# A graph attention layer on one core: the node table's blocks dealt anew to the rounds

## The chip, the cores and the metric

The kernel runs on one core of a Trainium2 chip. The metric is device time in microseconds (us), the median of several executions of the whole kernel. A profiled execution is a separate one; its own time and its span (first to last instruction) are given where they are used.

## The reference, cut to what matters

100,000 nodes with 128 features, 50,000 edges sorted by `dst`, 4 heads of 32 features:

```python
h = (x @ W_node).reshape(N, H, F)
score = s_src[src] + s_dst[dst] + s_edge        # s_dst = einsum(h, a_dst)
score = where(score >= 0, score, 0.2 * score)
alpha = segment_softmax(score, dst)
agg = segment_sum(alpha[..., None] * h[src], dst)
out = agg / maximum(deg, 1)
y = layernorm(x + out)                          # over the 128 features
```

## The kernel before, in words

**Tiles and groups.** The 50,000 edges are 391 tiles of 128, in groups of 32 tiles, and 16 pairs of tiles to a group. Each tile's source rows of x are gathered from DRAM by GpSimd with one indirect DMA (`gather`, L528) into `ring`. TensorE transposes them together with the edge features (`turn`, L718 and L719), ScalarE copies the result (L903), TensorE multiplies by the weights (`project`, L746 and L753), ScalarE copies that back (L918, L919). DVE then makes the softmax of a group in steps that alternate with TensorE's short transposes (`softmax_turn`). Weighted messages are transposed (`expand`, L792 and L795), summed along the sorted edges with a DVE scan (L1333) and transposed back (`back`, L803). The result z is put by GpSimd into the DRAM array y at the last edge of each destination.

**The node table.** The score needs s_dst of each edge's destination. For the first three groups (96 tiles) GpSimd gathers the destination's row of x as well (`gather_own`, L533), and `turn_own` (L728) and L751 project it. From the fourth group on the score is looked up in a table over all nodes. That table is made from x in 196 blocks of 512 nodes, called quads in the code: SyncE loads two blocks at a time into one of four buffers `x_buf` (L446), TensorE turns a block with four transposes (`q_turn`, L633), ScalarE copies it (L954), and TensorE multiplies it by a small weight, eight recorded matmuls (`q_dot`, L644). A load waits until the block pair four loads earlier has been turned. The whole table must be there before the first lookup.

**The rounds.** Blocks 0 to 9 are done in the early stage, between index computations on DVE that TensorE helps with (`early_0` to `early_extras`). Then come four rounds of 16 slots. Round i turns and projects group i, a pair of tiles in each slot; it makes the softmax of group i-1 and the scans of group i-2. Every slot also does its share of node blocks, as `ROUND_QUADS` and `QUADS` deal them: half of them before `expand`, half after. The order on TensorE and ScalarE is written out by hand and each runs it in order, so that an operation which waits holds up all that follows.

**What else hangs on the slots.** ScalarE issues ten copies of 5.12 MB each (L987), which together copy x to y in DRAM: at every second slot of the first round and at the first and third slots of the second. SyncE loads the edge features for 16 tiles at a time (`load_edges`, L462, 2,048 runs of 256 bytes). Their place among the loads of x is computed from the slot in which a block is dealt (`SLOT_OF`, L485), and each also waits for a number of turned pairs (L460).

**GpSimd.** It gathers for 96 tiles, source and destination (192 gathers). Then it waits for all ten copies (L547), and puts z tile by tile: 96 plain puts (L552), and 295 that add to y (L556). After each eight puts it waits for the eight before them to land, and gathers 16 tiles more at first, 8 later.

**After the rounds.** Sixteen slots look up what the table gives for the fourth group and for the extra windows (`spread`, `look_up`), together with the scans of the third group. The main stage runs groups five to thirteen. The last stage is the layer norm: SyncE loads 25 chunks of y (L507) when their puts have landed, DVE and ScalarE normalize, and ScalarE issues the store to the output (L1052).

Of the kernel before, what the change touches and what calls it, by code (L numbers as in the profile page):

```python
# [17 lines left out]
def gnn_residual_layernorm(nc, x, src, dst, edge_attr, w_node, w_edge, attn, out):  # L18
# [13 lines left out]
    NS = -(-N // (4 * P))  # L32
# [50 lines left out]
    def own_cell(t):  # L83
        return own_block(t // PB) * PB + t % PB

    FIRST = 10
    ROUND_QUADS = (40, 52, 52, NS - 154)
    QUADS = []
    for a, n in zip((10, 50, 102, 154), ROUND_QUADS):
        for s in range(16):  # L90
            QUADS.append(list(range(a + n * s // 16, a + n * (s + 1) // 16)))
    SLOT_OF = {n: i for i, q in enumerate(QUADS) for n in q}
    assert len(SLOT_OF) == NS - FIRST

    with ExitStack() as ctx:
# [265 lines left out]
        for h in range(H):  # L361
            a, b = h * GT, (h + 1) * GT
# [206 lines left out]
        def _(pe):  # L569
            def early_0():  # L570
                pe.wait_ge(src0_rows, 1)
                pe.transpose(mix[0][:, 0:P], rows_f[:, 0, 0, :], ident[:])
                pe.transpose(mix[0][:, P:2 * P], dst_f[:, 0, :], ident[:]).then_inc(src0_cols, 1)

            def early_ends():
                pe.wait_ge(end_dve, 1)
                for b in range(NB):
                    mm = pe.transpose(stage[0:1, b * P:(b + 1) * P], end_max[:, b, P:P + 1], ident[:])
                mm.then_inc(end_pe, 1)

            def early_carry():
                pe.wait_ge(end_dve, 2)
                for b in range(NB):
                    mm = pe.transpose(mix[0][:, b:b + 1], end_row[:, b * P:(b + 1) * P], ident[0:1, 0:1])
                mm.then_inc(end_pe, 1)

            def early_columns():
                pe.wait_ge(cols_dve, 1)
                for n, (k, bank) in enumerate(((0, mix[0]), (3, stage), (4, mix[0]), (1, stage), (2, mix[0]))):
                    if n == 2:  # L590
                        pe.wait_ge(src_ready, 2)
                    if n == 3:
                        pe.wait_ge(lo_ready, 1)
                    if n == 4:
                        pe.wait_ge(hi_ready, 1)
                    for b in range(NB):
                        mm = pe.transpose(bank[:, b * P:(b + 1) * P], rows_f[:, k, b, :], ident[:])
                    mm.then_inc(cols_pe, 1)

            def early_spans():  # L600
                pe.wait_ge(ext_dve, 1)
                pe.matmul(stage[:, 0:ET], ident[:, 0:1].to_broadcast([P, P]), hi_col, start=True, stop=True)
                pe.matmul(mix[0][:, 0:ET - 1], ident[:, P - 1:P].to_broadcast([P, P]), hi_col[:, 0:ET - 1],
                          start=True, stop=True)
                pe.matmul(mix[0][:, ET - 1:ET], ident[:, LAST - 1:LAST].to_broadcast([P, P]), hi_col[:, ET - 1:ET],
                          start=True, stop=True).then_inc(ext_pe, 1)

            def early_hots():
                pe.wait_ge(ext_dve, 2)
                for b in range(NB):  # L610
                    n = min(P, ET - b * P)
                    mm = pe.transpose(mix[0][0:n, b * P:b * P + NX], put_extra[:, b * P:b * P + n], ident[0:NX, 0:NX])
                mm.then_inc(ext_pe, 1)

            def early_extras():
                pe.wait_ge(ext_dve, 3)
                for k, c in ((3, 0), (4, P)):
                    for b in range(NB):
                        n = min(P, ET - b * P)
                        pe.matmul(stage[:, c:c + NX], rows_f[0:n, k, b, :], hot_t[0:n, b, 0:NX],  # L620
                                  start=(b == 0), stop=(b == NB - 1))
                pe.matmul(stage[:, 2 * P:2 * P + NX], ones[0:NX, :], b_diag[0:NX, 0:NX], start=True, stop=True)
                pe.transpose(stage[0:1, 3 * P:3 * P + NL], need_col[0:NL, :], ident[0:NL, 0:NL]).then_inc(ext_pe, 1)

            def q_turn(n):
                c = n // 2
                if n % 2 == 0:
                    pe.wait_ge(x_in[c % XB], 16 * (c // XB + 1) + (16 if n + 2 == NS else 0))
                if n >= 2:
                    pe.wait_ge(q_xT, n - 1)  # L630
                rows = TAIL if n == NS - 1 else P
                for u in range(4):
                    ins = pe.transpose(q_bank[n % 2][:, u * P:u * P + rows],  # L633
                                       x_buf[0:rows, c % XB, 4 * (n % 2) + u, :], ident[0:rows, 0:rows])
                ins.then_inc(q_turned, 1)

            def q_dot(n):
                pe.wait_ge(q_xT, n + 1)
                if n % QG == 0 and n:
                    pe.wait_ge(q_out, n // QG)  # L640
                rows = TAIL if n == NS - 1 else P
                for u in range(4):
                    a = (n % QG * 4 + u) * H
                    ins = pe.matmul(q_psum[0:rows, a:a + WQ], q_work[n % 2][:, u * P:u * P + rows], w_wide[:],  # L644
                                    start=True, stop=True)
                ins.then_inc(q_mm, 1)

            def q_quads(quads):
                for n in quads:
                    q_turn(n)  # L650
                    if n == 0:
                        pe.wait_ge(w_ready, 1)
                    else:
                        q_dot(n - 1)
                    if n == NS - 1:
                        q_dot(n)
# [150 lines left out]

            pe.wait_ge(pool_id, 1)
            early_0()
            q_quads([0, 1])  # L810
            early_ends()
            q_quads([2])
            early_carry()
            q_quads([3])
            early_columns()
            q_quads([4, 5])
            early_spans()
            q_quads([6, 7])
            early_hots()
            q_quads([8, 9])  # L820
            early_extras()
            for i in range(KG + 1):
                a, s_, b = i, i - 1, i - 2
# [43 lines left out]
            for i in range(KG + 1, NG + 2):  # L867
                a, s_, b = i, i - 1, i - 2
# [25 lines left out]
        def _(act):  # L894
# [74 lines left out]
            def q_quads(quads):  # L969
                for n in quads:  # L970
                    q_copy(n)
                    if n % QG == 0 and n:
                        q_store(n // QG - 1)
                    if n == NS - 1:
                        q_store(NQO - 1)

            piece = N // 10
            q_quads(range(FIRST))
            for i in range(KG + 1):
# [480 lines left out]
```

## Time and profile before

| | us |
|---|---|
| runs of the kernel before | 1605.4, 1599.36, 1601.9 (median 1601.9) |
| profiled execution, its own time | 1596.84 |
| its span | 1595.0 |
| TensorE matmul busy | 984.9 (62%) |
| GpSimd busy | 1032.3 (65%) |
| DVE busy | 759.1 (48%) |
| ScalarE busy | 752.9 (47%) |
| mean granted TensorE clock | 0.809 of full speed |

No engine is busy for much more than six tenths of the span, so the shares say little; the stages have different limits. The slices (the span in 40 parts of 39.9 us, one digit for tenths busy) show where each engine is full. The waits say who was waited for, and the chain says which work, followed back from the end, set the time. DMA queue 1 carries what SyncE issues, queue 10 what ScalarE issues (up to 276 us, the copies), and queue 0 what GpSimd issues.

### The profile page before, as it was taken

The page shows a single profiled execution, that of the slowest core. Times are in us where ns is not written, and L with a number is a line of the kernel's source. Part 1 is how long each engine was busy: PE and PEld are TensorE (multiplying, and loading weights), DVE is VectorE, ACT ScalarE, POOL GpSimd, SP SyncE. Part 2 cuts the span into 40 slices and gives each one's busy share as a digit, 9 for nine tenths or more (in the row PEclk, how much of TensorE's full clock was granted, in tenths as well). Part 3 has the DMA queues.
Part 4 walks back from the last instruction along what each step waited for, and adds up shares of the span by engine and source line. Part 5 has one row for each costly group of instructions (what it writes and reads, how often), then busy time and mean ns, then how long its engine had stood idle before and what let it go on. Part 6 is the DMA issues. An engine that isn't in the chain of part 4 may idle for free.

```text
span 1595.0 us, 23048 instructions
## 1 busy us (share of the span) xinstructions
PE 984.9 (62%) x7371; PEld 873.7 (55%) x7371; DVE 759.1 (48%) x2436; ACT 752.9 (47%) x2211; POOL 1032.3 (65%) x892
## 2 busy tenths in 40 slices
PE   5655443999999977788889889989875000000000
PEld 4655443999999855577777777777653000000000
DVE  6200000013234455446666666656666878777720
ACT  1222221545555400034555556556544988777821
POOL 7777771002577777777788878888888876786000
PEclk9877676999999999999999999989955555555555
DMA  7899998445666411123334334335456999999810
GB/s 203 306 342 342 314 341 282 149 144 161 185 191 204 113 54 52 52 67 59 73 54 72 53 58 67 57 55 111 38 88 141 277 373 382 369 377 354 315 68 35
DMA packets 149198, 278.20 MB, mean 174 GB/s; under 512 B 67220, under 2 KB 107704, under 8 KB 142032
## 3 DMA queue, kind: packets, MB, share of 16 engines
q1 hardware_dynamic: 83476, 116.75, 22.3%
q0 software_dynamic: 61136, 57.60, 20.8%
q10 hardware_dynamic: 4470, 102.40, 16.7%
q8 instruction: 62, 1.02, 0.3%
q14 instruction: 54, 0.44, 0.1%
HBM read 199.85 MB, written 128.02 MB: 206 GB/s over the span
## 4 chain that ended last, share of the span: by engine, by line
PE 48%; DMA 25%; DVE 15%; ACT 5%; issue 4%; SPq 1%; DVEq 0%; ACTq 0%
DMA x_buf<-in_x_dram 11%; PE proj L644 9%; PE turned L659 6%; PE look L695 4%; DMA x_buf<-y 4%; PE mix L792 4%; PE proj L746 4%; DVE st L1404 4%; PE mix L795 3%; PE look L633 2%; DMA out_dram<-x_buf 2%; PE mix L633 2%; PE look L675 2%; PE turned L718 2%; DVE work L1209 2%
## 5 line engine op out<-in xcount | busy, mean ns | idle before, releaser
L556 POOL DMA_INDIRECT y<-ring,put_col x295 | 464.6, 1575 | 115.6 <-issue 91.3
L528 POOL DMA_INDIRECT ring<-in_x_dram,src_col x391 | 378.5, 968 | 121.4 <-issue 118.9
L644 PE MATMUL proj<-w_wide,s_add 128*128 128x96 f32 x1568 | 214.4, 283 | 0.5 <-ACT looked L962 0.5
L552 POOL DMA_INDIRECT y<-ring,put_col x96 | 93.9, 978 | 174.2 <-DVE ring L1343 149.5
L644 PEld LDWEIGHTS proj<-w_wide,s_add 128*128 128x128 f32 x1568 | 202.7, 202 | 1.8 <-issue 1.1
L1333 DVE TENSOR_TENSOR_SCAN work<-decays,work,mix 128x256 f32<-128x256 f32 x195 | 143.9, 738 | 87.3 <-ACT decays L933 80.2
L659 PE MATMUL turned<-ident 128*128 128x384 f32 x394 | 170.5, 516 | 0.0
L932 ACT ACTIVATE decays<-wm 128x2 f32<-128x2 f32 x196 | 40.3, 205 | 234.1 <-PE mix L795 233.1
L954 ACT ACTIVATE s_add<-look 128x512 f32<-128x512 f32 x98 | 58.6, 598 | 182.5 <-PE look L633 182.5
L903 ACT ACTIVATE work<-turned 128x384 f32<-128x384 f32 x195 | 95.6, 490 | 98.4 <-PE turned L719 93.1
L633 PE MATMUL look<-ident,x_buf 128*128 128x128 f32 x392 | 63.2, 287 | 122.0 <-DMA x_buf<-in_x_dram 122.0
L1209 DVE TENSOR_SCALAR work<-look,p_f 128x256 f32<-128x256 f32 x132 | 63.5, 481 | 147.9 <-PE look L675 145.5
L792 PE MATMUL mix<-ident,wm 128*128 128x128 f32 x391 | 87.3, 308 | 70.2 <-DVE ring L1321 32.9
L746 PE MATMUL proj<-w_all,work 128*128 128x132 f32 x782 | 125.3, 284 | 0.0
L941 ACT ACTIVATE ring<-mix,inv_deg 128x128 f32<-128x128 f32 x295 | 92.2, 363 | 67.6 <-PE mix L803 66.7
L1040 ACT ACTIVATE ring<-ring,nbias,rstd 128x128 f32<-128x128 f32 x300 | 117.8, 479 | 5.0 <-ACT ring L1040 2.5
L918 ACT ACTIVATE ring<-proj 128x256 f32<-128x256 f32 x196 | 75.0, 383 | 92.5 <-PE proj L753 81.8
L633 PEld LDWEIGHTS look<-ident,x_buf 128*128 128x128 f32 x392 | 48.6, 151 | 123.3 <-DMA x_buf<-in_x_dram 123.2
L533 POOL DMA_INDIRECT ring<-in_x_dram,dst_col x96 | 93.0, 969 | 29.3 <-issue 29.3
L746 PEld LDWEIGHTS proj<-w_all,work 128*128 128x128 f32 x782 | 106.4, 196 | 0.2
L695 PE MATMUL look<-looked,work 128*128 x656 | 93.8, 266 | 13.4 <-issue 10.2
L695 PEld LDWEIGHTS look<-looked,work 128*128 128x128 f32 x656 | 88.0, 195 | 21.4 <-issue 21.3
(257 smaller groups left out, 2128.4 us busy)
## 6 DMA issues: line engine op xcount, KB each, us to landing
y<-in_x_dram ACTq DMA_DIRECT2D x10, 5000.0 KB, 21.6
x_buf<-in_x_dram SPq DMA_DIRECT2D x97, 512.0 KB
ring<-y SPq DMA_DIRECT2D x12, 2048.0 KB, 13.0
out_dram<-ring ACTq DMA_DIRECT2D x12, 2048.0 KB, 13.6
ef<-in_edge_attr_dram SPq DMA_DIRECT2D x24, 512.0 KB
x_buf<-y SPq DMA_DIRECT2D x6, 2048.0 KB
looked<-y SPq DMA_DIRECT2D x6, 2048.0 KB, 12.8
out_dram<-x_buf ACTq DMA_DIRECT2D x6, 2048.0 KB
```

The source lines that it names most:

```text
L528: nc.gpsimd.indirect_dma_start(ring[:, cell(t), :], None, x, bass.IndirectOffsetOnAxis(ap=src_col[:, t:t + 1], axis=0)).then_inc(got[cell( ...
L556: nc.gpsimd.indirect_dma_start(y, bass.IndirectOffsetOnAxis(ap=put_col[:, t:t + 1], axis=0), ring[:, cell(t), :], None, compute_op=ALU.add ...
L633: ins = pe.transpose(q_bank[n % 2][:, u * P:u * P + rows], x_buf[0:rows, c % XB, 4 * (n % 2) + u, :], ident[0:rows, 0:rows])
L644: ins = pe.matmul(q_psum[0:rows, a:a + WQ], q_work[n % 2][:, u * P:u * P + rows], w_wide[:], start=True, stop=True)
L659: pe.matmul(bank[:, 0:3 * P].rearrange("p (k e) -> p k e", k=3), ident[:], ident[:].unsqueeze(1).to_broadcast([P, 3, P]), start=True, stop ...
L695: ins = pe.matmul(look_at(o)[:, a:a + WIN * H], lo_hot[j % 2][:, u * P:(u + 1) * P], q_all[:, bass.ds(base, WIN), :].rearrange("p k h -> p ...
L746: pe.matmul(bank[:, u * HW:(u + 1) * HW], xT[b][:, u * P:(u + 1) * P], w_all[:], start=(u == 0), stop=False, skip_group_check=True)
L792: pe.transpose(bank[:, (2 + u) * P:(3 + u) * P], wm[g % 2][:, RR + 2 * m + u:RR + 2 * m + u + 1].to_broadcast([P, P]), ident[:])
L903: act.activation(xT[b], bank[:, 0:3 * P], ACT.Copy).then_inc(xT_full, 1)
L1040: act.activation(row, row, ACT.Identity, scale=rstd[b][0:n, r:r + 1], bias=nbias[b][0:n, r:r + 1]).then_inc(norm_act, 1)
L1209: dve.tensor_scalar(lo_hot[j % 2][:, 0:n * P], spread_at(j)[:, 0:n * P], p_f[:], None, ALU.is_equal).then_inc(hot_full, 1)
L1333: dve.tensor_tensor_scan(zT[b][:, 0:n * P], decay[b][:, 0:n * P], mix_of(k)[:, 0:n * P], initial, ALU.mult, ALU.add).then_inc(scan_full, 1)
```

## The change

It deals the 196 blocks anew. Before, 10 blocks were done in the early stage and 40, 52, 52 and 42 in the four rounds; now it is 4 and then 12, 18, 26 and 136. The blocks in the early stage stand between other steps of it than before.

```diff
-    FIRST = 10
-    ROUND_QUADS = (40, 52, 52, NS - 154)
+    FIRST = 4
+    ROUND_QUADS = (12, 18, 26, NS - 60)
     QUADS = []
-    for a, n in zip((10, 50, 102, 154), ROUND_QUADS):
+    for a, n in zip((4, 16, 34, 60), ROUND_QUADS):
         for s in range(16):
             QUADS.append(list(range(a + n * s // 16, a + n * (s + 1) // 16)))
...
             early_0()
-            q_quads([0, 1])
+            q_quads([0])
             early_ends()
+            q_quads([1])
+            early_carry()
+            early_columns()
             q_quads([2])
-            early_carry()
+            early_spans()
             q_quads([3])
-            early_columns()
-            q_quads([4, 5])
-            early_spans()
-            q_quads([6, 7])
             early_hots()
-            q_quads([8, 9])
             early_extras()
```

## Rows read from the trace of the kernel before

**Rows 1.** The page's slices, 40 of 39.9 us: tenths busy.

```profile
PE   5655443999999977788889889989875000000000
POOL 7777771002577777777788878888888876786000
DMA  7899998445666411123334334335456999999810
```

**Rows 2.** Windows of the span, all engines (two answers).

```profile
core 0: us, PE busy (x) PEld busy (x) DVE busy (x) ACT busy (x) POOL busy (x), PEclk, DMA share, GB/s
52.00:276.00 224.00, 108.23 (x873) 106.80 (x871) 3.95 (x17) 50.23 (x125) 149.77 (x158) 0.73 0.99 333
276.00:547.00 271.00, 270.53 (x2446) 269.02 (x2446) 75.86 (x200) 145.05 (x377) 115.84 (x120) 0.99 0.56 167
...
700.00:1200.00 500.00, 436.73 (x3093) 368.05 (x3092) 316.44 (x757) 271.46 (x950) 404.61 (x314) 0.93 0.40 66
```

**Rows 3.** Lines 719 and 633 up to 276 us: min/median/max ns, first and last start.

```profile
L719 PE MATMUL turned<-ident,ef x19: 272/273/273, 52.5 to 242.6; 128*128 128x128 f32 x19
...
L633 PE MATMUL look<-ident,x_buf x120: 272/273/476, 11.0 to 273.0; 128*128 128x128 f32 x120
...
L633 PE MATMUL mix<-ident,x_buf x116: 272/273/476, 11.9 to 244.5; 128*128 128x128 f32 x116
```

**Rows 4.** The chain from 276 to 547 us, shares by line.

```profile
by line: PE proj L644 44.2%; PE look L633 11.1%; PE mix L633 10.9%; PE proj L746 7.8%; PE turned L718 4.0%; PE proj L751 3.9%; PE proj L753 3.3%; PE mix L803 3.1%; PE mix L795 2.6%; PE mix L792 2.6%; PE turned L728 2.4%; PE turned L719 1.8%
```

**Rows 5.** The chain from 40 to 300 us: start, length, what.

```profile
43.65 0.91 PE mix L612 x4
...
49.46 2.29 PE stage L620 x16
...
54.72 30.99 DMA x_buf<-in_x_dram
...
138.03 42.12 DMA x_buf<-in_x_dram
```

**Rows 6.** DMA queues from 146 to 166, 126 to 132, 135 to 140 us.

```profile
q10 hardware_dynamic: 113, 6.21, 91.3%
q0 software_dynamic: 113, 0.26, 5.3%
q1 hardware_dynamic: 48, 0.01, 0.3%
...
q0 software_dynamic: 478, 0.99, 55.2%
q1 hardware_dynamic: 478, 0.92, 43.8%
...
q1 hardware_dynamic: 1862, 1.15, 85.8%
```

**Rows 7.** Line 987, the copies; and ScalarE's activation for block 6.

```profile
L987 ACTq DMA_DIRECT2D y<-in_x_dram x10: 497/498/622, 48.0 to 242.4; - x10
...
36.40 0.60 ACT L954 ACTIVATE s_add<-look 128x512 f32<-128x512 f32 x1 [2.61 <-PE look L633]
```

**Rows 8.** Line 528 from 20 to 275 us, tiles 5 to 95.

```profile
L528 POOL DMA_INDIRECT ring<-in_x_dram,src_col x91: 947/952/1492, 19.2 to 247.4; - x91
```

**Rows 9.** GpSimd's waits, 300 to 412 and 412 to 1280 us: total, times, longest.

```profile
POOL y L552 <- DVE ring L1343: 142.1, 7, 117.2
...
POOL y L552 <- DVE ring L1343: 7.4, 8, 5.3
```

**Rows 10.** GpSimd in order of time from 717 to 746 us.

```profile
741.26 1.64 POOL L556 DMA_INDIRECT y<-ring,put_col  x1 [0.30 <-issue]
```

**Rows 11.** SyncE's queue, waits from 1230 us on: total, times, longest.

```profile
SPq L505 <- DMA out_dram<-ring: 114.7, 10, 15.1
```

## The prediction

> **What bounds the kernel now.** I read the page's slices first [rows 1]. DMA is near its limit from the second to the sixth slice (to about 276 us), while TensorE falls to three and four tenths; then TensorE is full to about 547 us; GpSimd stands still in between and is the busiest engine afterwards. The windows put numbers on it [rows 2]: from 52 to 276 us DMA is 0.99 busy at 333 GB/s and TensorE works 108 of 224 us; from 276 to 547 us TensorE works 270.5 of 271 us.
>
> Next, how far the work is at 276 us [rows 3]: 19 slots of the rounds have had their turn (L719) and 59 of the 196 node blocks theirs (236 transposes of L633, four to a block). So 45 slots and 137 blocks are left for the full stretch. The chain of that stretch, by line, gives their price [rows 4]: L644 and L633 are 66.2% of 271 us, 179 us, or 1.31 us a block; L746, L751, L753, L718, L728 and L719 are 23.2%, 63 us, or 1.4 us a slot; L792, L795 and L803 are 8.3%.
>
> The chain before 276 us consists of five waits for a load of x_buf, of 31 to 42 us, with short work between them; two of the five stand in [rows 5]. What holds those loads is seen in the DMA queues [rows 6]. While a copy x to y is under way (146 to 166 us), queue 10 moves 6.21 MB in 20 us, and the gathers on queue 0 get just as many packets as queue 10 does, 113, which is 0.26 MB or four gathers of 64 KB: one in 5 us. GpSimd issues one in 1.27 us (tiles 5 to 95 between 19.2 and 247.4 us, two gathers a tile [rows 8]). When no copy is under way (126 to 132 us) they get 0.99 MB in 6 us, a gather in 0.4 us. A copy's packet is large (6.21 MB over 113) and takes its turn on one of 16 engines for 16 x 20 / 113 = 2.8 us; a load's packet is 2 KB. So a block load of 512 KB, some 270 packets, needs 48 us beside copies, and an edge load with its 2,048 runs of 256 bytes can hardly move: it went through in the gap before a copy started (1,862 packets from 135 to 140 us). One copy of 5.12 MB takes 5.12/6.21 x 20 = 16.5 us.
>
> The kernel before issues its ten copies from 48.0 to 242.4 us [rows 7], two between two waits for loads: the waits ration the copies, and each gap lets loads and gathers catch up.
>
> After the rounds GpSimd's queue runs nearly without a gap: 142 us of waiting for z before 412 us, 7.4 us after it [rows 9], and the first accumulating put goes out at 741.3 us right behind a gather [rows 10]. But the last stage does not wait for it: SP's waits after 1230 us are for stores that free a buffer, led by 114.7 us [rows 11]. So the end follows TensorE: what moves the end of the fourth round moves the end of the kernel by as much.
>
> **The change, part by part.** No block, copy, gather or slot is added or removed. What moves is order. Blocks 4 to 9 leave the early stage (6 x 1.31 us, beside the DVE chain that sets its length); the rounds get 12, 18, 26 and 136 blocks instead of 40, 52, 52 and 42. The copies stay tied to slots: eight at the even slots of the first round, two in the second. SP's edge loads stay tied to slots too, so they now come after fewer x loads.
>
> First copy: ScalarE issues it after block 3's activation instead of block 9's. Block 3 now stands where block 6 stood, so that is at about 37 us [rows 7] instead of 48. The rounds start at about 49 instead of 52.5 us, as blocks 8 and 9 leave the space between L612 and L620 [rows 5] and DVE then sets the pace. Slots 0 and 1 hold one block, so the second copy goes out at about 58 us. By then tile 20 or so is gathered (95 less 190 us over 2.54 us a tile [rows 8]), so slots 2 to 9 find their data and pass at 3 to 5 us each, and the third to sixth copies are issued by 85 us. There the copies pile up, where the kernel before had two at a time. From now on a gather takes 5 us and a slot needs four: slots 10 to 13 last until about 140 us, slots 14 and 15 until about 175 to 180 us, and TensorE has little else to do, for a slot has 0.75 blocks. Copies two to eight end at 58 + 7 x 16.5 = 174 us; the ninth is issued at the first slot of the second round, some 8 us later, and ends at 58 + 8 x 16.5 + 8 = 198 us. Slot 16 needs the edge load of tiles 32 to 47, queued behind three block loads: by then it has had about half of its packets, and the other half at 478 to 1,862 packets in 5 or 6 us [rows 6], beside the gathers, takes about 11 us. TensorE is full from about 209 us on.
>
> At 209 us only 16 slots and 16 blocks are done, against 19 and 60 at 276 us before. To the 271 us of [rows 2] come 44 blocks x 1.31 = 58 us and 3 slots x 1.5 = 4 us, and I add 10 us: 3 for the half clock after idling (the granted clock is 0.73 up to 276 us [rows 2]), 6 for the tenth copy, issued two slots later, which holds the next edge load back, 1 for the third round. The fourth round then ends at 209 + 271 + 62 + 10 = 552 us, against 547: **5 us later**. Nothing is gained, as the 67 us by which TensorE starts its full stretch sooner are paid with the blocks that it used to do between the waits.
>
> GpSimd starts its puts at about 250 us instead of 367, which costs and gains nothing here: in the fourth round z comes every 14 us for two tiles, it waits, and its first accumulating put needs z of the fifth round, about 188 us after the fourth round's end. It had 7 us of lag there; that is the most it can win, and nobody waits for it. In the fourth round a slot has 8.5 blocks, 11 us, against x loads issued six blocks (7.9 us) ahead of use. No copy is under way then, so I cost this at nothing; an edge load in front of one could cost 1 us, twice.
>
> The sum against the profiled execution: 1596.8 + 5 = 1602 us. The median of the runs shown, 1601.9 us, is 5 us above that execution, so I forecast **1607 us**, no change that shows: a measurement here can tell about 0.5%, 8 us. The time at which TensorE becomes full is good to 15 us either way (one copy's length), so this case by itself gives 1590 to 1622 us.
>
> **The rivals.** *Loads are not held back by a pile of copies.* Then DMA moves the same 75 MB by 276 us, with all three light rounds done (their last gather goes out at 249 us anyway), and 136 x 1.31 = 178 us and 16 slots x 2.2 = 36 us are left: the round ends at 490 us, 57 us sooner, 1545 us. Against it stand [rows 6]: packets are shared out by number. The Trainium skill, in DMA: Bandwidth & Descriptors, section "SWDGE vs HWDGE vs iDMA", has a packet as at most about 4,096 bytes and as the point where a DMA engine switches; by that a copy could hold a load's packet up only briefly, and this rival would be right. The trace disagrees for these copies, at 6.21 MB in 113 packets.
>
> *The catch-up is faster.* If GpSimd's queue holds back its gathers during the pile, the edge load has the engines to itself in the gaps and passes at the 1,862 packets of 5 us; with one more gap, TensorE is full 20 us sooner: 1586 us.
>
> *Slower: the light slots don't fill TensorE.* With one or two blocks a slot, each step (turn, ScalarE's copies, project, DVE's scan, back) waits for the one before. The stage after the rounds shows this: with no blocks at all TensorE works 436.7 of 500 us there [rows 2]. One eighth of idle time over the second and third rounds (3 to 4.4 us of work a slot, 120 us) is 17 us on top of my 5: 1623 us. It decides from 0.3 us a slot on. For it speaks that the rounds lose the filler which kept them at no idle; against it, that one block (1.31 us) nearly covers ScalarE's copies.
>
> **How the numbers follow.** Forecast 0.55, of which 0.11 is faster than by 0.5%, 0.27 within and 0.17 slower. Loads not held back 0.08, all faster. Faster catch-up 0.14: 0.12 faster, 0.02 within. Light slots 0.20: 0.04 within, 0.16 slower. Left over 0.03: 0.01 within, 0.02 slower. Sums: faster 0.31, same 0.34, slower 0.35. The range from 1576 to 1632 leaves out the first rival and the ends of the last two, about 0.17.
>
> **What would show it.** Right: copies two to six issued within 35 us; gathers landing after 30 us and more; TensorE's slices two to five lower than before, full from about 209 us and to about 552 us; GpSimd's first put near 250 us; the stages after the rounds of the same length. Wrong: TensorE full at 190 us or not before 225 us; idle time on TensorE between 210 and 340 us beyond 10 us; waits for x_buf in the fourth round; SP waiting for GpSimd after 1230 us.

## The result, and the profile after

The changed kernel takes 1607.7 us (median of 18 runs, 1600.1 to 1616.4), the kernel before 1599.5 us in the same sessions (1590.7 to 1605.4). The ratio is 1.0051, 95% interval 1.0029 to 1.0074: slower by about 8 us. The profiled executions differ by more, 1616.4 against 1596.8 us, as the one of the changed kernel is the slowest of its 18 runs.

The page's slices of the changed kernel:

```profile
PE   3732268999999977789898889889865000000000
POOL 7777771477643367752788888888888875875000
DMA  7899994457776511112343433434456899999810
```

Against [rows 1] TensorE is emptier from 80 to 200 us (3, 2 and 2 tenths instead of 5, 5 and 4), not from 40 to 80 us (7 instead of 6), and fuller from 200 to 279 us (6 and 8 instead of 4 and 3). GpSimd has work from 279 to 399 us (4, 7 and 7 tenths), where it did nearly nothing before (0, 0 and 2). Windows of the changed kernel (two answers; per engine us busy and instructions, then granted clock, DMA share, GB/s):

```profile
core 0: us, PE busy (x) PEld busy (x) DVE busy (x) ACT busy (x) POOL busy (x), PEclk, DMA share, GB/s
52.00:276.00 224.00, 115.04 (x808) 111.88 (x808) 11.75 (x42) 52.38 (x153) 150.12 (x158) 0.68 0.89 294
...
52.00:214.00 162.00, 59.99 (x391) 57.30 (x391) 3.01 (x13) 25.87 (x76) 122.67 (x130) 0.63 0.96 321
214.00:262.00 48.00, 41.05 (x293) 40.77 (x294) 4.15 (x17) 18.62 (x54) 27.45 (x29) 0.77 0.85 265
262.00:356.00 94.00, 92.76 (x837) 91.20 (x836) 37.93 (x100) 51.62 (x154) 41.93 (x43) 1.00 0.45 132
356.00:562.00 206.00, 204.83 (x1871) 203.33 (x1871) 34.75 (x89) 104.74 (x224) 110.87 (x115) 1.00 0.70 210
```

Up to 276 us TensorE does 808 recorded matmuls, 65 fewer than in [rows 2]. It is busy for 115 us with them, more than the 108 us of before: 142 ns a matmul instead of 124, at a granted clock of 0.68 instead of 0.73 and with another mix of operations. Most of the loss lies before 214 us, where DMA is 0.96 busy. What TensorE waits for there is the next view, its waits from 52 to 276 us (total, times, longest):

```profile
PE turned L718 <- DMA ring<-in_x_dram,src_col: 50.6, 3, 29.6
PE turned L718 <- issue: 25.5, 1, 25.5
PE look L633 <- DMA x_buf<-in_x_dram: 19.3, 2, 12.3
PE turned L728 <- DMA ring<-in_x_dram,dst_col: 12.3, 2, 6.2
```

In the kernel before, the same view had one row:

```profile
PE look L633 <- DMA x_buf<-in_x_dram: 115.8, 5, 28.6
```

Now the gathers are late (63 us), and one wait of 25.5 us has no releaser by the profile. It ends with the first turn of the second round, in TensorE's order of time:

```profile
213.96 0.66 PE L718 MATMUL turned<-ident,ring 128*128 128x128 f32 x2 [25.49 <-issue]
```

The pile is seen where ScalarE issues the copies (L985 is the line that was L987), in order of time from 30 to 80 us, from 80 to 90 and from 115 to 230 us:

```profile
36.73 0.62 ACTq L985 DMA_DIRECT2D y<-in_x_dram  x1
62.62 0.50 ACTq L985 DMA_DIRECT2D y<-in_x_dram  x1
68.52 0.50 ACTq L985 DMA_DIRECT2D y<-in_x_dram  x1
73.94 0.50 ACTq L985 DMA_DIRECT2D y<-in_x_dram  x1
79.84 0.50 ACTq L985 DMA_DIRECT2D y<-in_x_dram  x1
...
85.26 0.50 ACTq L985 DMA_DIRECT2D y<-in_x_dram  x1
...
120.79 0.50 ACTq L985 DMA_DIRECT2D y<-in_x_dram  x1
150.63 0.50 ACTq L985 DMA_DIRECT2D y<-in_x_dram  x1
188.51 0.50 ACTq L985 DMA_DIRECT2D y<-in_x_dram  x1
222.46 0.50 ACTq L985 DMA_DIRECT2D y<-in_x_dram  x1
```

and in the DMA queues from 100 to 130 us, which answer to the first lines of [rows 6]:

```profile
DMA packets 528, 10.18 MB, mean 339 GB/s; under 512 B 127, under 2 KB 127, under 8 KB 380
q10 hardware_dynamic: 177, 9.47, 90.7%
q0 software_dynamic: 175, 0.38, 4.6%
q1 hardware_dynamic: 176, 0.33, 3.8%
```

All three queues get the same number of packets, 175 to 177 in 30 us; the copies' packets carry 9.47 MB of it. Only 148 of all the packets are of 8 KB or more, and 9.47 MB over 148 is 64,000 bytes each. The gathers get 0.38 MB, six in 30 us, so a slot with four of them takes 20 us.

The last block's multiplication (L644, last start) is at 563.5 us against 548.0 us before, 15.5 us later in these two executions. From there to the end of the span (1614.6 and 1595.0 us) it is 1051 us after and 1047 us before: what followed is the same to 4 us. GpSimd's first put is at 286.6 us instead of 366.8, its first accumulating put at 753.9 instead of 741.3 us, after a wait of 28 us for z; SyncE waits for no put after 1230 us in either kernel.

### The profile page after: what moved, and what is told of

It reads as the page before. It is cut to its first block, busy times and chain, and to the rows that moved or that the text cites. A ratio compares the mean times of both kernels' runs of the same rounds, so it can differ in the third digit from the quotient of the medians.

```text
span 1614.6 us, 23049 instructions
## 1 busy us (share of the span) xinstructions
PE 996.8 (62%) x7371; PEld 881.4 (55%) x7371; DVE 759.2 (47%) x2436; ACT 755.5 (47%) x2211; POOL 1032.6 (64%) x892
## 4 chain that ended last, share of the span: by engine, by line
PE 49%; DMA 15%; DVE 13%; issue 7%; ACT 6%; another core or an unknown queue 4%; POOL 3%; SPq 0%; DVEq 0%; ACTq 0%
PE proj L644 10%; PE turned L659 6%; PE look L695 4%; PE mix L792 4%; PE proj L746 4%; DMA x_buf<-y 4%; DVE st L1402 3%; PE mix L795 3%; DMA ring<-y 3%; PE look L633 3%; DMA out_dram<-ring 2%; ACT ring L1038 2%; PE mix L633 2%; PE look L675 2%
## 5 line engine op out<-in xcount | busy, mean ns | idle before, releaser
L644 PE MATMUL proj<-w_wide,s_add 128*128 128x96 f32 x1568 | 209.9, 279 | 1.2 <-ACT looked L960 1.2
L644 PEld LDWEIGHTS proj<-w_wide,s_add 128*128 128x128 f32 x1568 | 198.3, 198 | 2.4 <-issue 2.2
L746 PE MATMUL proj<-w_all,work 128*128 128x132 f32 x782 | 129.9, 291 | 1.3 <-ACT work L901 1.3
L718 PE MATMUL turned<-ident,ring 128*128 128x128 f32 x391 | 79.7, 287 | 76.1 <-DMA ring<-in_x_dram,src_col 50.6
L718 PEld LDWEIGHTS turned<-ident,ring 128*128 128x128 f32 x391 | 55.9, 153 | 120.4 <-issue 52.8
L746 PEld LDWEIGHTS proj<-w_all,work 128*128 128x128 f32 x782 | 110.2, 202 | 2.4 <-ACT work L901 2.2
```

What stands on the lines that cost most here:

```text
L718: pe.transpose(bank[:, u * P:(u + 1) * P], ring[:, cell(t), :], ident[:])
L746: pe.matmul(bank[:, u * HW:(u + 1) * HW], xT[b][:, u * P:(u + 1) * P], w_all[:], start=(u == 0), stop=False, skip_group_check=True)
```

## The experiments

All were timed against the kernel before on the same chip; what one kernel gains over another is the difference of their medians. Its median was 1602.3 us beside experiments 1, 2, 5 and 6, 1600.5 us beside 3, 4, 7 and 8, and 1601.0 us beside 9 to 12.

**1. The new deal, the copies further apart.**

```diff
-                    v = 8 * i + s // 2
-                    if s % 2 == 0 and v < 10:
+                    v = (16 * i + s) // 4
+                    if (16 * i + s) % 4 == 0 and v < 10:
```

> The changed kernel with the ten copies issued at every fourth slot instead of every second; nothing else moves. Theory (the copies pile up in the first round, and while they run a gather takes 5 us and a slot needs four): no two copies are under way at once, so a slot of the second and third round takes 5 to 6 us, the first turn of the second round comes near 135 us instead of 214, the fourth round ends near 515 us instead of 562, and the kernel takes 1550 to 1570 us. Rival (the light slots or the dense fourth round cost the time, wherever the copies are): no gain, 1600 us or more.

Measured: 1582.0 us, ratio 0.9897 (0.9853 to 0.9941), 26 us less than the changed kernel. The turn of slot 16, in order of time:

```profile
135.24 0.66 PE L718 MATMUL turned<-ident,ring 128*128 128x128 f32 x2 [3.27 <-issue]
```

It comes at 135 us, as expected, 79 us sooner. The deal is the same to the block, so the rival falls: 26 us of the changed kernel's time hang on where the copies stand. (What the deal costs beside that is in experiment 6.) One premise of mine did not hold: the third and fourth copies still go out 11 and 12 us after the one before (at 70.5, 81.8 and 93.4 us), closer than the 16.5 us that a copy takes, so a smaller pile is left. And the fourth round ends at 531 us (L644's last start, 531.4) and not at 515: TensorE waited 40 us for x_buf in the second and third rounds, which I had left out, and 22 us for gathers. That makes 1582 us, above the 1550 to 1570 us that I gave.

**2. The new deal, smaller packets.** The copies keep their slots and bytes.

```diff
-  y[v * piece:(v + 1) * piece, :].rearrange("(p r) f -> p r f", p=125)
+  y[v * piece:(v + 1) * piece, :].rearrange("(a p c) f -> p a (c f)", p=16, c=25)
...
-  x[v * piece:(v + 1) * piece, :].rearrange("(p r) f -> p r f", p=125)
+  x[v * piece:(v + 1) * piece, :].rearrange("(a p c) f -> p a (c f)", p=16, c=25)
```

> The changed kernel with each copy cut into runs of 12,800 bytes instead of packets of 64,000; the same bytes, at the same slots. Theory (engines share by number of packets): a turn behind a copy's packet falls from 2.8 to about 0.6 us, a gather beside a copy from 5 to about 1.4 us, and the edge load is still slow with its 128 packets an engine; the first turn of the second round comes near 180 us, the fourth round ends near 530 us, the kernel takes 1565 to 1585 us. Rival (DMA bandwidth alone decides, not the size of packets): no change against the changed kernel, 1608 us within 8.

Measured: 1595.7 us, ratio 0.9977 (0.9945 to 1.0009), 12 us less than the changed kernel, where I had expected 23 to 43 us. The fourth round ends at 543 us and not near 530. The gathers now keep up; DMA queues from 130 to 150 us:

```profile
q10 hardware_dynamic: 486, 6.00, 79.7%
q0 software_dynamic: 486, 0.98, 17.1%
q1 hardware_dynamic: 487, 0.12, 2.7%
```

Queue 0 moves 0.98 MB in 20 us, 15 gathers, where it moved four in [rows 6]. Queue 1 shows what was left: 487 packets, but only 0.12 MB, which is the edge load in its 256-byte runs. The wait at slot 16 is longer than in the changed kernel, 62 us. It starts sooner, as the slots ahead of it are done by 131 us, and ends sooner, at 193 us instead of 214 (expected near 180):

```profile
PE turned L718 <- issue: 62.4, 1, 62.4
```

**3. The new deal, four buffers for edge features**, so that the first four edge loads go ahead of the copies (the other lines of the edit count the buffers by NE instead of 2).

```diff
-        ef = sb("ef", [P, 2, EH, DE])
+        NE = 4
+        ef = sb("ef", [P, NE, EH, DE])
...
-                if h >= 2:
-                    sp.wait_ge(turned_full, EH // 2 * (h - 1))
+                if h >= NE:
+                    sp.wait_ge(turned_full, EH // 2 * (h - NE + 1))
...
-            nh = 2
+            for h in range(2, NE):
+                load_edges(h)
+            nh = NE
```

> The changed kernel with four buffers for edge features instead of two, so that the edge loads of the first two rounds are issued before the first copy; the later ones keep their places. Theory (the first turn of the second round, at 214 us, waits for an edge load that goes at one 256-byte packet an engine for each packet of a copy): that turn comes at 185 to 195 us, TensorE is full from about 226 us with 24 slots done, the fourth round ends near 540 us instead of 562, and the kernel takes 1583 to 1595 us. Rival (gathers or block loads hold slot 16 just as long): the turn stays near 214 us and the time at 1608 us within 8.

Measured: 1595.1 us, ratio 0.9960 (0.9934 to 0.9986), 13 us less than the changed kernel, at the upper end of the 1583 to 1595 us expected. In TensorE's order of time the wait at slot 16 is gone (the turn comes at 188 us), and the next long one is for a block load, after the ninth and tenth copies have gone out at 188 and 194 us (L636 is the line that was L633):

```profile
227.98 1.11 PE L636 MATMUL look<-ident,x_buf 128*128 128x128 f32 x4 [11.87 <-DMA x_buf<-in_x_dram]
```

So the wait without a releaser was for the edge load. The waits for gathers stay (66 us). The fourth round ends at 545 us (expected near 540).

**4. Half of the change: the old early stage, the new light rounds.**

```diff
-    ROUND_QUADS = (40, 52, 52, NS - 154)
+    ROUND_QUADS = (12, 18, 26, NS - 66)
...
-    for a, n in zip((10, 50, 102, 154), ROUND_QUADS):
+    for a, n in zip((10, 22, 40, 66), ROUND_QUADS):
```

> Half of the change: the old early stage with its ten blocks, and the new light rounds (12, 18, 26, then 130). Theory (the early stage only moves the first copy, 48 instead of 37 us, and gives back six blocks, 8 us): the fourth round ends 0 to 6 us later than the changed kernel's, 1604 to 1616 us. Rival (the early order was what cost): 1600 us or less.

Measured: 1609.7 us, ratio 1.0055 (1.0029 to 1.0082), the same as the whole change, as expected, though the fourth round ended at 559 us, 5 us sooner than in the changed kernel and not 0 to 6 us later. The rounds' deal carries the change; nothing shows that the early stage is worth anything either way.

**5. The old deal, smaller packets**, with the edit of experiment 2.

> The kernel before with each copy cut into runs of 12,800 bytes. Theory (up to 276 us DMA is full in it, so smaller packets change the order and not the sum): 1592 to 1605 us, the waits for x_buf shorter and more of them. Rival (there too the size of packets holds the blocks back): 1560 to 1580 us.

Measured: 1577.5 us, ratio 0.9850 (0.9809 to 0.9891). My theory missed and the rival holds. Window of this kernel, columns as above:

```profile
52.00:276.00 224.00, 147.87 (x1032) 144.97 (x1031) 5.13 (x22) 60.37 (x147) 149.85 (x157) 0.76 0.97 345
```

TensorE does 1032 matmuls there instead of the 873 of [rows 2]. DMA is about as busy (0.97 against 0.99), but it moves more, 345 GB/s against 333. Its queues from 52 to 276 us, in the kernel before and then in this one:

```profile
q10 hardware_dynamic: 946, 50.30, 62.9%
q1 hardware_dynamic: 10656, 13.63, 19.0%
...
q10 hardware_dynamic: 4130, 50.82, 60.1%
q1 hardware_dynamic: 11807, 15.86, 21.6%
```

The copies moved no less than before. The loads of SyncE moved 2.2 MB more, eight to nine blocks, and that is most of the 2.7 MB by which DMA moved more in all. So it is not shown that smaller packets helped by letting loads past the copies; more bytes in the same time and a better order within it are not separated here. The fourth round ends at 528 us.

**6. The old deal, the copies further apart**, with the edit of experiment 1.

> The kernel before with the ten copies at every fourth slot instead of every second. Theory: copies then run beside the stretch in which DMA was only 0.56 busy and TensorE full; four slots hold 13 blocks and 16 gathers and a copy, 9.5 MB or 28 us of DMA, so the fourth round ends near 475 us instead of 547 and the kernel takes 1525 to 1550 us. Rival (the end follows GpSimd, whose puts wait for the last copy): 1590 us or more.

Measured: 1561.9 us, ratio 0.9775 (0.9728 to 0.9822). Window of this kernel:

```profile
52.00:276.00 224.00, 176.51 (x1417) 174.68 (x1416) 10.66 (x40) 81.07 (x201) 148.53 (x157) 0.86 0.92 308
```

TensorE does 1417 matmuls up to 276 us, although DMA moves less than before, 308 GB/s. Its queues there:

```profile
q10 hardware_dynamic: 680, 36.35, 45.1%
q1 hardware_dynamic: 16815, 22.05, 30.3%
```

Here the order decides: 14 MB of copies are put off, and SyncE's loads get 22.1 MB instead of 13.6. The rival falls, but the time lies above my 1525 to 1550 us: the round ends at 511 us and not near 475, as 63 us of waits for x_buf stay.

With the copies at every fourth slot the new deal (experiment 1) is 20 us slower than the old one. So close copies are not what makes the changed kernel slower than the one before: putting them further apart gives the old deal 40 us and the new one only 26. Up to 276 us the old deal has turned 92 blocks in 29 slots here, the new one 43 in 39 slots (a quarter of L633's transposes, and L719's). The blocks that are missing are what TensorE does later, when it is full. How much of the 20 us is due to the smaller pile left in experiment 1 stays open.

**7. The old deal, both edits.**

> The kernel before with both: copies at every fourth slot, in runs of 12,800 bytes. Theory (63 us of waits for x_buf are left with spread copies, most of them behind one copy's packets): the fourth round ends near 495 us instead of 511, the kernel takes 1540 to 1555 us. Rival (what is left is bandwidth): 1562 us within 8, as with spread copies alone.

Measured: 1545.6 us, ratio 0.9653 (0.9626 to 0.9680); the fourth round ends at 495 us. Both are as expected. GpSimd comes closer to the end here. Its waits from 250 to 1250 us and SyncE's from 1190 to 1500 us have these:

```profile
POOL y L552 <- DMA y<-in_x_dram: 97.6, 1, 97.6
```

```profile
SPq L507 <- POOLq L566: 20.0, 1, 20.0
SPq L507 <- POOLq L561: 9.7, 2, 9.5
```

GpSimd stands 98 us until the last copy has landed, and in the last stage SyncE waits 30 us for puts, where the kernel before has no such wait after 1230 us. That these waits cost time does not show: from the last block's multiplication to the end of the span it is 1050 us, as in the other kernels.

**8. A deal half way (26, 35, 39, 86), copies at every fourth slot, large packets.**

> Copies at every fourth slot, and a deal half way between the two: 10 blocks early, then 26, 35, 39 and 86. Theory (with the pile gone, every block taken from the light rounds is one that TensorE could have done while DMA was the limit): between the 1562 us of the old deal and the 1582 us of the new one, 1568 to 1576 us. Rival (an optimum in between): below 1560 us.

Measured: 1558.4 us, ratio 0.9731 (0.9700 to 0.9761). I expected 1568 to 1576, so my theory missed: not every block taken from the light rounds costs time. The lightest deal is the worst; the round ends at 502 us against 511 and 531. Whether the deal half way is better than the old one is open: its lead over experiment 6 in the medians is 3 us, which the intervals do not separate.

**9. The same with runs of 12,800 bytes.**

> The deal half way, copies at every fourth slot in runs of 12,800 bytes. Theory (smaller packets let the loads through, and the lighter second round brings the last copy, for which GpSimd waits, forward): fourth round ends near 488 us against 502 with large packets, no wait of SyncE for GpSimd in the last stage, 1538 to 1548 us. Rival (with fewer blocks before 276 us the smaller packets have nothing to let through): 1558 us within 8.

Measured: 1542.4 us, ratio 0.9602 (0.9534 to 0.9670). The time is as expected; the round ends at 494 us and not at 488, and SyncE waits 5 us for puts, not none. This is the fastest of all in the median, though not separated from experiment 7.

**10 and 11. Copies at every third slot**, runs of 12,800 bytes, with the deal half way and with the old one.

> The same with copies at every third slot. Theory: the last copy lands near 255 us instead of 300, GpSimd starts its puts when z is there, but DMA is full sooner and TensorE waits more for loads; the fourth round ends 0 to 10 us later than with every fourth slot, 1540 to 1555 us.

> The old deal, copies at every third slot in runs of 12,800 bytes. With every fourth slot GpSimd stood 98 us until the last copy had landed, and SyncE waited 30 us for it in the last stage, 1546 us. Theory (the end has gone over to GpSimd's queue there): the last copy lands near 300 us instead of 346, GpSimd's first put comes at 300 to 350 us, and although the fourth round ends 5 us later or more, the kernel is not slower, 1538 to 1550 us. Rival (the end still follows TensorE): slower by the 5 to 15 us by which the fourth round ends later.

Measured: 1569.6 us (0.9745 to 0.9874) and 1568.1 us (0.9740 to 0.9851), 27 and 22 us slower than with every fourth slot. I expected 0 to 10 us, and no loss at all with the old deal, so both theories missed. GpSimd does start sooner (first put at 331 instead of 347 us with the old deal, last copy issued at 282 instead of 325), but the rounds end at 517 and 512 us, 23 and 17 us later, and the kernels are slower by that and 4 or 5 us more. The rival holds: the end follows TensorE. One slot of spacing is worth 22 to 27 us here.

**12. Every third slot, the deal half way, four edge buffers.**

> The deal half way, copies at every third slot in runs of 12,800 bytes, four edge buffers. Theory (edge loads of 256-byte packets beside copies are what the lighter rounds still wait for): 5 to 12 us less than the same with two edge buffers. Rival (copies in short runs and spread hold no edge load up for long): the same within 5 us.

Measured: 1560.2 us, ratio 0.9753 (0.9712 to 0.9793), 9 us less than experiment 10, as the theory has it, though the intervals overlap.

Over all fourteen kernels the end of the span follows the last block's multiplication after 1043 to 1057 us, while that multiplication moves from 494 to 564 us. The ends of the rounds therefore explain the times to within 14 us, in single executions.

## Why the prediction was right, and where it was not

**The time and the range.** Forecast 1607 us, measured 1607.7. The ratio, 1.0051, lies on the bound of 0.5% that I drew between no change and slower, so "no change that shows" is barely met, and with 18 runs the interval is clear of 1. The chances of 0.34 and 0.35 did not tell these two apart. Luck has a part in the 1607: I forecast 5 us more and got 8, and I added them to a median of 1601.9 us, which turned out as 1599.5 over 18 runs. In the profiled executions the fourth round ended 15.5 us later, not 5; the one of the changed kernel lies 9 us above its median.

**What bounds the kernel.** Right: the end follows the end of the fourth round. Its time to the end of the span is the same to 4 us before and after, and to 14 us over all kernels, down to an end at 494 us.

**The pile.** It came, and for the reason given; its sizes were partly off. The first copy went out at 36.7 us (37 forecast), the second at 62.6 (58), the third to sixth by 85.3 us (85). The turns of slots 10 and 16 come at 92 and 214 us, 20 us a slot. Slots 10 to 13 lasted until about 150 us (140 forecast), slots 14 and 15 until 188 (175 to 180). A packet for each queue in turn was seen in the counts, and experiments 1, 2 and 3 each took away one side of it (the copies' spacing, the packet's size, the edge load's place), each with a gain of 12 to 26 us. The pile is a cost of the changed kernel, but not the reason why the new deal gains nothing, as with the copies further apart it loses 20 us to the old one (experiments 1 and 6). The reason is the other half of the prediction: TensorE is full from 214 instead of 276 us, but with fewer matmuls behind it, 808 instead of 873 by 276 us.

**The slot that waits for the edge load.** Forecast 209 us, measured 214, and experiment 3 shows that it is this load. The pile's arithmetic had the ninth copy at 182 us; it was issued at 188.5. TensorE then stood for 25.5 us.

**The 10 us added.** Too small. From 214 us to the end of the fourth round it took 350 us, where the 271 and 62 us make 333: 17 us over, not 10. The window 214 to 262 us shows nearly all of them. 7 us are one wait for x_buf, a block load issued at 220.5 us, just ahead of the tenth copy, and not the edge load that I had charged 6 us to:

```profile
246.65 1.12 PE L633 MATMUL look<-ident,x_buf 128*128 128x128 f32 x4 [6.95 <-DMA x_buf<-in_x_dram]
```

Most of the rest is the clock, for which I had 3 us: the granted clock is 0.77 there, and 293 matmuls take 140 ns each, where the full stretch of [rows 2] has 111 at 0.99, so about 9 us more. The fourth round ended at 564 us against 552 forecast, 5 us of it from the start and 7 us from this term.

**Light slots.** The rival was given 0.20 and fell. From 262 to 562 us TensorE is busy 297.6 of 300 us; slots of the second round follow each other every 3 us. My sign against the prediction, idle time beyond 10 us from 210 to 340 us, did occur (11.9 us), but not by light slots: 4 us are the end of the wait for the edge load and 7 us the wait for x_buf.

**GpSimd.** Its first put came at 287 us, not near 250: the first z is made in the third round, whose first turn comes at 282 us, and by the prediction's own figures, 209 us and 3 to 4.4 us for each of the 16 slots of the second round, that was 257 us at the earliest. Its first accumulating put came 190 us after the end of the round (188 forecast).

**Loads not held back by a pile.** The rival with 0.08 fell for the kernel as it is, by the counts above; in them the copies' packets are 53 KB on average (9.47 MB over 177). The page of the Trainium skill that it stood on, DMA: Bandwidth & Descriptors, also says in its section "Queues, rings and completion order" that an engine goes round its queues packet by packet, and this the trace bears out, with 177, 175 and 176. With packets of at most 12,800 bytes (experiments 2 and 5) the rival's direction comes back, but at 12 and 25 us of gain, far from 57.

**Readings that were off.** The sum has 60 blocks at 276 us where [rows 3] give 59, which is 1.3 us. The price of 2.2 us a slot in the first rival comes from no row; the shares of [rows 4] give 1.9. 1607 less 15 is 1592, not 1590. The "five waits of 31 to 42 us" are pieces of the chain and count the loads' time; TensorE itself stood for 115.8 us, at most 28.6 at a time. In two of the five (at 138 and 233 us) most of the piece, 33.6 and 31.4 us, is the load's issue on SyncE, right behind an edge load, which the prediction did not see.

**A wrong reason on the way.** I took the stretch up to 276 us as bound by bytes in the old kernel, and expected nothing of experiment 5. Experiment 6 contradicts it: with fewer bytes TensorE got further, as told there. The prediction did not rest on it for its sum, but it would have misled anyone who looked for the gain: there are 40 us in the copies' spacing, 25 us in their packets and 55 in both, and none that shows in any deal tried.

## What to carry to other kernels

When work is dealt anew over slots, list what else is issued by slot number: here the copies were tied to slots, and lighter slots let them pile up. Then ask where the work goes. Blocks taken from a stage that waits for DMA were no saving, as TensorE had to do them in a stage where it was full. Background copies want distance from each other in time; here only slots were varied, and every fourth was better than every second or third. Copies in runs of 12,800 bytes did better than in packets of 64,000 with either deal; shorter ones were not tried. If DMA is full and an engine idle, look at whose bytes go first before calling it a bandwidth limit.

## What the runs showed of the hardware

Beside a copy, three queues got 177, 175 and 176 packets in 30 us, whatever their size: 53, 2.2 and 1.9 KB on average. An edge load of 2,048 packets of 256 bytes suffers most: TensorE stood 25.5 us for it behind packets of 64,000 bytes, until 214 us, and 62.4 us behind those of 12,800, until 193 us. Cutting the copies into runs of 12,800 bytes cost DMA nothing that shows: 345 GB/s from 52 to 276 us, against 333.

A load issued on SyncE right behind an edge load can hold the queue of issues. The longest issue of a block load, where the median is 0.37 us, before and after (count, ns at least, median and most):

```profile
L446 SPq DMA_DIRECT2D x_buf<-in_x_dram x97: 367/368/33647, 4.5 to 527.5; - x97
...
L446 SPq DMA_DIRECT2D x_buf<-in_x_dram x97: 367/368/83535, 4.5 to 546.9; - x97
```

The first starts at 138.0 us, behind the edge load issued at 133.4 us; the second at 100.4 us, behind the one issued at 78.3 us. What makes the issue wait is not shown.
